# Attention scores from two rounded fp32 parts, two heads per pair of row halves, and maxima over two banks

### What is the reference?

```python
def xattn(Q_in, ctx):                     # both layers; layer 1 adds biases
    q = split_heads(Q_in @ Wq)            # (4, 16, 512, 16), fp32
    k = split_heads(ctx @ Wk)             # (4, 16, 1601, 16)
    v = split_heads(ctx @ Wv)
    scores = einsum('bhqd,bhkd->bhqk', q, k) / sqrt(16)
    return merge_heads(softmax(scores) @ v) @ Wo

x = x + xattn0(layernorm(x), ctx)
x = x + moe0(layernorm(x))
x = x + xattn1(layernorm(x), ctx)
x = x + moe1(layernorm(x))
```

### What does the change do?

q and k are split into two parts of rounded fp32 (`F32R`), each in the projection straight from PSUM: ScalarE writes the high part of a chunk and VectorE the low one. Three combinations of parts are stacked, 48 rows, and two rows for the shift. A `Quad` holds two heads at once: one from row 0 on, the other from row 64 on. A step of the maxima makes two matmuls, of 402 columns each, into two banks, and VectorE takes both maxima in one instruction (32 steps to a unit). Scores to exponentiate come in pairs of heads, each of 50 rows. The four banks of the maxima are two slots of two.

```diff
-PARTS = 3
-PAIRS = [(0, 0), (0, 1), (1, 0), (1, 1), (0, 2), (2, 0)]
-STACK = HD * len(PAIRS)
+PARTS = 2
+STACK = HD * len(PASSES)
 SHIFT = 2
-CUT = -(-NKEY // len(KCH))
-RUNS = [(k0, min(CUT, NKEY - k0)) for k0 in range(0, NKEY, CUT)]
-NRUN = len(RUNS)
-MAXES = TT * G * NRUN
+DUO = 2
+DUOS = G // DUO
+HALF = P // DUO
+DEPTH = HALF + STACK + SHIFT
+NRUN = len(KCH)
+CUT = -(-NKEY // NRUN) + -(-NKEY // NRUN) % 2
+RUNS = [min(a * CUT, NKEY - CUT) for a in range(NRUN)]
+NRS = 2
+MAXES = TT * DUOS * NRUN
...
-                self.keys = sb(st, f"a{l}_kst{r}", [STACK + SHIFT, G, NKEY], BF16)
-                self.queries = sb(st, f"a{l}_qst{r}", [STACK + SHIFT, G, S], BF16)
+                self.keys = sb(st, f"a{l}_kst{r}", [DEPTH, DUOS, NKEY], F32R)
+                self.queries = sb(st, f"a{l}_qst{r}", [DEPTH, DUOS, S], F32R)
...
-                for s, (kpart, qpart) in enumerate(PAIRS):
-                    at = slice(s * HD, (s + 1) * HD)
-                    for dst, src in ((self.keys, kparts[self.l][kpart]), (self.queries, qparts[self.l][qpart])):
-                        sp.dma_start(dst[at], one(src, u).rearrange("o (j d) n -> d (o j) n", d=HD)).then_inc(self.loaded, 16)
+                for s, (kpart, qpart) in enumerate(PASSES):
+                    for x in range(DUO):
+                        at = slice(x * HALF + s * HD, x * HALF + (s + 1) * HD)
+                        for dst, src in ((self.keys, kparts[self.l][kpart]), (self.queries, qparts[self.l][qpart])):
+                            duos = one(src, u).rearrange("o (j x d) n -> x d (o j) n", x=DUO, d=HD)
+                            sp.dma_start(plain(dst[at]), duos[x]).then_inc(self.loaded, 16)
...
-                                nc.scalar.copy(parts[m][:, 0, :], full[m][:]).then_inc(high, 1)
...
-                        def seconds(b, m):
-                            dve.wait_ge(high, b * NC + m + 1)
-                            ks = Steps(dve, kstep, b * NC + m)
-                            ks.link(nc.vector.tensor_tensor(rest[m][:], full[m][:], parts[m][:, 0, :], ALU.subtract))
-                            nc.vector.tensor_copy(parts[m][:, 1, :], rest[m][:]).then_inc(two, 1)
+                        def low_chunk(b, n):
+                            m, k0, kn = CHUNKS[n]
+                            kind, half, _ = COMBOS[m]
+                            dve.wait_ge(k_high, b * NCH + n + 1)
+                            dst, src, hi = parts[m][:, LOW, k0:k0 + kn], kps[n % KB][:, 0:kn], plain(parts[m][:, HIGH, k0:k0 + kn])
...
+                                ins = nc.vector.tensor_tensor(dst, src, hi, ALU.subtract)
+                            ins.then_inc(k_done, 1)
...
-                run = [ps(st, n_(f"run{k}"), [P, BANK]) for k in range(NRUN)]
+                run = [ps(st, n_(f"run{k}"), [P, DUO, BANK]) for k in range(NRS)]
...
-                            t, j, a = n // (G * NRUN), n // NRUN % G, n % NRUN
+                            t, j, a = n // (DUOS * NRUN), n // NRUN % DUOS, n % NRUN
                             pe.wait_ge(run_free, v * MAXES + n + 1)
-                            k0, kn = RUNS[a]
-                            nc.tensor.matmul(run[a][:, 0:kn], qst[r][0:STACK, j, t * P:(t + 1) * P],
-                                             kst[r][0:STACK, j, k0:k0 + kn], start=True, stop=True).then_inc(run_ready, 1)
+                            for x in range(DUO):
+                                at = slice(x * HALF, x * HALF + STACK)
+                                last = nc.tensor.matmul(run[n % NRS][:, x, 0:CUT], qst[r][at, j, t * P:(t + 1) * P],
+                                                        kst[r][at, j, RUNS[a]:RUNS[a] + CUT], start=True, stop=True)
+                            last.then_inc(run_ready, 1)
...
-                                for j in range(G):
-                                    n = t * G + j
-                                    pe.wait_ge(exp_done, u * SLOTS + n + 1)
...
-                                    nc.tensor.matmul(score[(r + n) % NS][0:kn, :], kst[r][:, j, k0:k0 + kn], qst[r][:, j, :],
-                                                     start=True, stop=True).then_inc(s_ready, 1)
+                                for j in range(DUOS):
+                                    n = t * G + j * DUO + DUO - 1
...
+                                    for x in range(DUO):
+                                        m, at = n - 1 + x, slice(x * HALF, x * HALF + STACK + SHIFT)
+                                        pe.wait_ge(exp_done, u * SLOTS + m + 1)
+                                        nc.tensor.matmul(score[(r + m) % NS][0:kn, :], kst[r][at, j, k0:k0 + kn], qst[r][at, j, :],
+                                                         start=True, stop=True).then_inc(s_ready, 1)
...
-                            a = n % NRUN
+                            a, j = n % NRUN, n // NRUN * DUO
                             dve.wait_ge(run_ready, v * MAXES + n + 1)
-                            nc.vector.reduce_max(part_max[r][:, n // NRUN, a:a + 1], run[a][:, 0:RUNS[a][1]], AX_X
+                            nc.vector.reduce_max(part_max[r][:, j:j + DUO, a], run[n % NRS][:, :, 0:CUT], AX_X
                                                  ).then_inc(run_free, 1)
```

More of the change, by code:

```diff
@@ L7 @@
 F32R = mybir.dt.float32r
-BF16 = mybir.dt.bfloat16
 ALU = mybir.AluOpType
@@ L264, in project @@
                 v_ready, v_done = sem(n_("v_ready")), sem(n_("v_done"))
-                high, kstep, two, split = sem(n_("high")), sem(n_("kstep")), sem(n_("two")), sem(n_("split"))
+                k_high = sem(n_("k_high"))
                 out_ = [sem(n_(f"out{m}")) for m in range(NC)]
@@ L288, in _ @@
                             nc.gpsimd.memset(ident[:], 0.0).then_inc(zeroed, 1)
[L289 to L293, removed]
+                            pool.wait_ge(zeroed, 1)
+                            nc.gpsimd.affine_select(out=ident[:], in_=ident[:], compare_op=ALU.not_equal, fill=1.0, base=0,
+                                                    pattern=[[-1, P]], channel_multiplier=1).then_inc(ids, 1)
                         nc.gpsimd.memset(vst[:], 1.0).then_inc(ones_set, 1)
-                        pool.sem_inc(split, NC)
+                        pool.wait_ge(ones_set, 1)
+                        first.ones(nc.gpsimd, ones_set)
                         with pool.Fori(0, B - 1) as b:
@@ L426, in step @@
                         def step(b, more):
[L427 to L444, removed]
-                                nc.scalar.copy(parts[m][:, 0, :], full[m][:]).then_inc(high, 1)
+                            for n, (m, k0, kn) in enumerate(CHUNKS):
+                                kind, half, _ = COMBOS[m]
+                                if k0 == 0:
+                                    act.wait_ge(out_[m], (b + 1) * 16 * PARTS)
+                                act.wait_ge(k_ready, b * NCH + n + 1)
+                                dst, src = parts[m][:, HIGH, k0:k0 + kn], kps[n % KB][:, 0:kn]
+                                if l:
+                                    bias = (bk_sb if kind == "k" else bq_sb)[:, half:half + 1]
+                                    ins = nc.scalar.activation(dst, src, ACT.Identity, bias=bias)
+                                else:
+                                    ins = nc.scalar.copy(dst, src)
+                                ins.then_inc(k_high, 1)
+                                if n == 2 and more:
+                                    root(b + 1)
                             if more:
@@ L502, in value @@
                             ins.then_inc(v_done, 1)
-                        def seconds(b, m):
-                            dve.wait_ge(high, b * NC + m + 1)
-                            ks = Steps(dve, kstep, b * NC + m)
-                            ks.link(nc.vector.tensor_tensor(rest[m][:], full[m][:], parts[m][:, 0, :], ALU.subtract))
-                            nc.vector.tensor_copy(parts[m][:, 1, :], rest[m][:]).then_inc(two, 1)
+                        def low_chunk(b, n):
+                            m, k0, kn = CHUNKS[n]
+                            kind, half, _ = COMBOS[m]
+                            dve.wait_ge(k_high, b * NCH + n + 1)
+                            dst, src, hi = parts[m][:, LOW, k0:k0 + kn], kps[n % KB][:, 0:kn], plain(parts[m][:, HIGH, k0:k0 + kn])
+                            if l:
+                                bias = (bk_sb if kind == "k" else bq_sb)[:, half:half + 1]
+                                ins = nc.vector.scalar_tensor_tensor(dst, src, bias, hi, ALU.add, ALU.subtract)
+                            else:
+                                ins = nc.vector.tensor_tensor(dst, src, hi, ALU.subtract)
+                            ins.then_inc(k_done, 1)
                         def step(b, more):
[L512 to L515, removed]
+                            for n in range(NCH):
+                                low_chunk(b, n)
```

(20 more changed lines are left out.)

82 lines of the change are left out of this document (38 added, 44 removed).

### Where does the old version spend its time?

One profiled execution on the slowest core, in us unless ns is written; L12 is line 12 of the kernel. 1 busy time (PEld: TensorE's weight loads), 2 busy tenths in 40 slices (PEclk: granted clock), 3 DMA queues, 4 the chain that ended last, 5 costly groups with the idle time before them and its releaser, 6 DMA issues. The chain is left out here.

```text
span 2377.8 us, 41667 instructions
## 1 busy us (share of the span) xinstructions
PE 2207.3 (93%) x12994; PEld 1244.6 (52%) x12994; DVE 1748.9 (74%) x3521; ACT 1283.8 (54%) x2343; POOL 424.6 (18%) x406
## 2 busy tenths in 40 slices
PE   6888999999999779999988889999999999689999
PEld 5742333333333368899987733333333332478888
DVE  6787888787887254788887789887888884555444
ACT  4416777676777532323325407776777778333332
POOL 2340000000000012566662230000000000023322
PEclk9978999999999889999998969999999999899999
DMA  5592443434350300112104682344444530200001
GB/s 173 208 223 36 65 61 54 57 56 58 55 72 7 103 24 22 63 36 71 58 1 159 198 172 38 50 64 55 61 55 60 66 49 16 54 27 15 25 14 36
DMA packets 106576, 161.56 MB, mean 68 GB/s; under 512 B 30912, under 2 KB 75568, under 8 KB 105368
## 3 DMA queue, kind: packets, MB, share of 16 engines
q1 hardware_dynamic: 102816, 146.32, 31.6%
q0 software_dynamic: 3584, 13.12, 1.6%
HBM read 112.32 MB, written 46.80 MB: 67 GB/s over the span
## 5 line engine op out<-in xcount | busy, mean ns | idle before, releaser
L809 DVE TENSOR_REDUCE a_part_max<-a_run 128x1 f32<-128x401 f32 (+1 forms) x2048 | 1026.5, 567 | 169.4 <-PE a_run L666 166.7
L783 ACT ACTIVATE a_prob<-a_score 128x512 f32<-128x512 f32 (+1 forms) x1664 | 893.6, 598 | 294.5 <-PE a_score L708 286.2
L666 PE MATMUL a_run<-a_kst,a_qst 96*128 96x401 bf16 (+1 forms) x2048 | 646.8, 351 | 10.4 <-DVE a_att L823 5.0
L708 PE MATMUL a_score<-a_qst,a_kst 98*128 98x512 bf16 (+1 forms) x1664 | 625.1, 385 | 25.5 <-ACT a_prob L783 10.2
L666 PEld LDWEIGHTS a_run<-a_kst,a_qst 96*128 96x128 bf16 x2048 | 198.9, 99 | 519.0 <-DVE a_part_max L809 348.4
L690 PE MATMUL a_o_ps<-a_prob,a_va 128*17 128x512 f32 (+1 forms) x3328 | 444.8, 604 | 5.5 <-ACT a_o_sb L770 4.2
L708 PEld LDWEIGHTS a_score<-a_qst,a_kst 98*128 98x128 bf16 (+1 forms) x1664 | 163.8, 100 | 207.6 <-ACT a_prob L783 70.5
L607 POOL TENSOR_TENSOR a_max_cols<-a_neg_max,a_zero 128x16 bf16<-128x16 f32 x32 | 7.1, 222 | 1155.2 <-DVE a_neg_max L814 1155.2
L1310 ACT ACTIVATE e_hidden<-e_hpre,e_b1c 128x512 f32<-128x512 f32 x64 | 44.0, 719 | 192.3 <-DVE e_hpre L1364 190.1
L1565 DVE TENSOR_TENSOR golden_hidden<-golden_sg,golden_ups 128x512 f32<-128x512 f32 x64 | 43.9, 688 | 127.6 <-PE golden_ups L136 84.1
L690 PEld LDWEIGHTS a_o_ps<-a_prob,a_va 128*17 128x17 f32 (+1 forms) x3328 | 57.5, 95 | 143.3 <-ACT a_prob L783 113.8
(11 more groups left out here) (208 smaller groups left out, 2447.9 us busy)
## 6 DMA issues: line engine op xcount, KB each, us to landing
a_kst<-kparts SPq DMA_DIRECT2D x192, 200.1 KB, 7.8
kparts<-p_parts SPq DMA_DIRECT2D x48, 400.2 KB, 3.7
vals<-p_vst SPq DMA_DIRECT2D x8, 1768.0 KB, 8.9
a_va<-vals SPq DMA_DIRECT2D x32, 442.0 KB, 11.0
cx<-in_ctx POOLq DMA_DIRECT2D x8, 1536.0 KB, 11.1
a_qst<-qparts SPq DMA_DIRECT2D x192, 64.0 KB, 8.1
e_srow<-score_rows SPq DMA_DIRECT2D x8, 1024.0 KB, 7.7
qparts<-p_parts SPq DMA_DIRECT2D x48, 128.0 KB, 2.5
```

The source lines that it names most:

```text
L666: nc.tensor.matmul(run[a][:, 0:kn], qst[r][0:STACK, j, t * P:(t + 1) * P], kst[r][0:STACK, j, k0:k0 + kn], start=True, stop=True).then_inc ...
L708: nc.tensor.matmul(score[(r + n) % NS][0:kn, :], kst[r][:, j, k0:k0 + kn], qst[r][:, j, :], start=True, stop=True).then_inc(s_ready, 1)
L783: nc.scalar.activation(prob[(t % 2 if t < KT - 1 else 2) * G + j][0:kn, :], score[(r + t * G + j) % NS][0:kn, :], ACT.Exp, scale=SCALE).th ...
L809: nc.vector.reduce_max(part_max[r][:, n // NRUN, a:a + 1], run[a][:, 0:RUNS[a][1]], AX_X).then_inc(run_free, 1)
```

### What were the times without the change?

| What | Value |
|---|---|
| Time, median of 3 runs | 2374.68 us |
| The profiled execution's span | 2377.8 us |
| TensorE matmul busy | 2207.3 us (93%) |
| TensorE weight load busy | 1244.6 us (52%) |
| VectorE busy | 1748.9 us (74%) |
| ScalarE busy | 1283.8 us (54%) |
| GpSimd busy | 424.6 us (18%) |
| First exponential of layer 0 and of its last unit's end | 191.9 and 800.6 us |

### What was expected?

VectorE was taken as the nearest limit, with TensorE's fixed order adding some 6 us a unit. Savings of 3.8 us a unit, about 120 us, and 6 us took 2374.7 to about 2250; it named 2255, range 2180 to 2340.

### Did it help?

The kernel got slower. The median is 2552.93 us (4 runs, 2529.97 to 2571.86) against 2376.99 us before (4 runs, 2367.52 to 2384.25). 2180 to 2340 us had been forecast.

The account below looks back on a forecast made before the run.

Parts of the forecast that it names:

- VectorE's own time: Attention's maxima on VectorE: 916 ns for 804 columns, 32 of them 29.3 us a unit, 2.8 less.
- Row halves at once, with less matmul time: Attention's score matmuls on TensorE: a pair takes 0.26 us if both halves work at once, freeing about 6 us a unit.
- I credit only a part: 1 us a unit less waiting: Waits among the attention's engines: 1 us a unit less, partly from half as many handshakes, partly cancelled by coarser slots.
- The coarser slots: Slots of the attention's maxima: said to cancel part of the saving in waiting; no size of their own.
- The fp32 weight loads: TensorE's paired matmuls in the attention: two loads of 130 ns each are about all a pair costs, 0.26 us.
- The way to be slower: TensorE in the attention: halves run in turn, weight loads not hidden, 10 us a unit, about 2690 us; chance of slower 0.08.
- 6 us less, from the first unit's maxima: First unit's maxima, taken alone in each layer: 2.8 us less each, entered in the sum as 6 us.
- no change in the projection: Projection: less work on all engines but a third more bytes of q and k stored, taken as equal.

### Why was the prediction wrong?

The main cause of the slowdown is the fp32 parts. Take the kernel with row halves, scores in pairs and maxima one bank at a time, in which TensorE does `weigh` between turning the maxima and waiting for ScalarE's copy of them. It took 2546.72 us with fp32 parts and 2333.69 us with bf16 parts of the same 48 rows, 213 us less. Without row halves, in the order of the kernel before, the fp32 parts made it 3344.57 us in place of 2374.61.

The profiled executions of the first two, 2534.5 and 2340.9 us, differ by 194 us. In the attention, 1358.8 and 1183.7 us, fp32 does two things. At the full clock a unit of four heads takes 38.9 us in place of 36.1, 90 us in 32 units. And 321 us are at the half clock in place of 109, which lose 115 us in place of 29 against each one's full-clock rate, 86 us more. Another 18 us lie ahead of the first exponentials of the two layers, although with fp32 the first unit's maxima end sooner (at 172.8 in place of 179.0 us in layer 0).

Point by point:

- **VectorE's own time: right.** The prediction worked out 916 ns for a maximum over 804 columns and 29.3 us a unit; it was 940 ns (962.4 us for 1024) and 30.1 us. But where the two-bank maxima stood alone, in the kernel before, they gained nothing: that kernel took 2430.37 us, 2.3% more.
- **Row halves at once, with less matmul time: right.** It put a pair at 0.26 us. In the timeline of the kernel after two pairs of maxima take 0.64 us and one takes 0.45, so a further pair costs 0.19 us, and the score matmuls' busy time fell by 378 us.
- **"I credit only a part: 1 us a unit less waiting": the step that failed.** The prediction took freed TensorE time as less waiting for the others. Instead VectorE's wait for TensorE grew by 217 us, from 166.7 to 383.6. With bf16 parts in the row halves the credit would have held: a unit took 1.5 us less at the full clock with VectorE's work unchanged, and VectorE waited 98.4 us. With fp32 parts in the same order it waited 297.3 us. The coarser slots have a part too, at least in the kernel before. Two banks at a time make two slots of 0.94 us where there were four of 0.50, so VectorE has one step ready ahead in place of three, while TensorE is away for 1.05 us in each `weigh`. There that raised the wait to 275.3 us and cost 1.8 us a unit at an unchanged clock.
- **The fp32 weight loads counted as throughput only.** The prediction priced them at 130 ns each behind one another, as all that a pair costs. But when TensorE has just been released by VectorE or ScalarE, its load and its matmul lie on the chain: 0.18 and 0.45 us in fp32, 0.09 and 0.34 us in bf16. If the matmul's 0.11 us is what counts, the 2.8 us a unit between fp32 and bf16 are some 25 such places, two in each of a unit's 13 key tiles (an estimate). The timelines show such places; no run tells the load and the matmul apart.
- **The clock had no term.** The attention ran at the full clock for 1179 of 1215 us before. After, 200 us were at the half clock, and that is 58 of the 146 us lost. Not the smaller busy share of TensorE carries this. With the same fp32 parts and no row halves 2021 of 2185 us were at the half clock, and 12 of the attention's 16 stretches at the full clock ended although TensorE had been busy all through them. Nor does a wait of TensorE right behind the turn of the maxima: put alone into the kernel before it cost 29 us and left the clock at 0.952.
- **The turn of the maxima was overlooked in the diff.** Once a unit TensorE turns the maxima into rows, ScalarE copies them, and after the change TensorE waits for that copy right behind the turn. In the kernel before this costs 1.0 us a unit (2403.68 us, 1.1%); taken out of the kernel after it gave back 0.3 us a unit at the full clock and nothing measurable in the whole.
- **The way to be slower** that it named had the halves run one after the other, 2690 us. They run at once; the loss came from elsewhere.
- **Outside the attention it had 6 us less, from the first unit's maxima, and no change in the projection; 9 us more were measured.** The projections let the first maxima start 7.0 and 5.8 us sooner in the two layers, and the maxima of a layer's first unit fell from 30.9 to 29.0 us, 1.9 in place of the 2.8 forecast. All of that was lost behind DMAs. TensorE waited 7.4 and 5.4 us for the second unit's loads, which it didn't before, and 10.8 and 11.1 us for the rows of the maxima in place of 7.2 and 2.7. No run changed this by itself.

The single effects don't add up to the whole. At the full clock, bf16 row halves took a unit from 37.6 to 36.1 us, fp32 parts from there to 38.9, and two-bank maxima with the wait right behind the turn to 40.4. But in the whole time the two-bank maxima, which alone cost 56 us, cost nothing on top of the fp32 row halves. Where TensorE does `weigh` ahead of its wait for the copy it was 2546.45 us with them and 2546.72 us without. Where it waits right behind the turn it was 2552.93 us with them and 2626.99 us without, with 527 us at the half clock.

What stays open is why fp32 matmuls of 48 and 50 rows lower the clock. It isn't the type alone: in the kernel before, the experts' fp32 matmuls of 128 rows, with 256 and 512 columns, kept the full clock from 956 to 1240 us. Nor is it 48 rows alone: with bf16 in row halves 109 us were at the half clock. Filling TensorE's waits with matmuls that add nothing brought the half clock's time from 200 to 138 us, but the kernel took 2613.15 us. A stack of fp32 with more rows was not tried.

### What carries over to other kernels?

Where three engines wait for one another, look at what stands on the chain between a bank's release and the next result, and at how much work stands ready in time, not in the number of handshakes. In the kernel before, two slots of 0.94 us lost against four of 0.50 us although VectorE had less to do; with the fp32 row halves they lost nothing. Price a change of the matmuls' type by the clock as well, and compare the time at either granted clock before anything else.

With bf16 parts the row halves gave 1.8%, and with fp32 parts they lost 7.4%. The bf16 kernel is no finished replacement: it stacks three of the six combinations of parts, so its scores are coarser, and all six need 96 rows, which don't fit in a half of 64. It shows what the type costs.

### What did the runs show of the hardware?

- fp32 matmuls of 48 and 50 rows, one by one, ran at a mean granted clock of 0.663 over the execution (0.55 from 300 to 1200 us, with TensorE over 99% busy); the kernel with bf16 ones of 96 and 98 rows had 0.95.
- Two matmuls from row 0 and from row 64 ran at once in fp32 and in bf16. The Trainium skill says so too, in "TensorE: Matmul & The Clock Gate", under "Why this matters for your kernels": matmuls of few rows that start in different row groups run concurrently. The trace agrees, with 0.19 us for a further fp32 pair of 402 columns (four in 0.64 us, two in 0.45), where before the change a further single bf16 matmul of 401 columns took 0.17 us (two in 0.51, one in 0.34).
- A weight load of 128 columns took 202 ns in fp32 after (48 rows) and 99 ns in bf16 before (96 rows); with bf16 and 48 rows it was 95 ns. The same page, under "Weight-path perf modes — Fast Weight Load (FWL) and DoubleRow", says that its fast load is on for 128 weights of a type other than FP32; the trace agrees with a factor of two.
- A maximum over two banks of 402 columns in one VectorE instruction took 940 ns of busy time, against 2 x 501 ns for two over one bank each: 6% less.
